# A graph attention layer with residual and normalisation: sums turned by plain transpositions, mask words of both halves transposed at once

## The chip, the cores and the metric

One core of one Trainium2 chip runs the whole program. The metric is the device time of one launch in microseconds. Before the change three runs took 946.24, 946.67 and 948.63 us; the median is 946.67. One further execution was profiled.

## The reference

`x` is 8192 x 128, `adj` is 8192 x 8192 of zeros and ones (268 MB as float32), `W` is 128 x 128 and `a` has 256 elements.

```python
Wh = x @ W
e_src, e_dst = Wh @ a[:128], Wh @ a[128:]
e = leaky_relu(e_src[:, None] + e_dst[None, :], 0.2)
mask = (adj > 0) | eye(N)
alpha = softmax(where(mask, e, -9e15), axis=1)
h = alpha @ Wh
out = layernorm(x + h)          # over the 128 features, eps 1e-5
```

## The kernel before, in words

Since the leaky relu has two linear pieces, a softmax numerator is the larger of two products of a row factor and a column factor. The kernel takes a factor out of each, so that a numerator is `min(max(rho[i], q[j]), mask[i, j])`: `rho` belongs to the row i, `q` to the source j, and the mask word is either zero or as large as can be. What is left of the column factor, `v[j]`, is multiplied into the projected features.

The 8192 target rows are cut into 16 groups (`NG`) of 512 (`GR`), and the 8192 sources into 64 tiles (`RT`) of 128. The output of a group is a sum over 64 tiles: `acc[feature, row] += whv[source, feature]^T pt[source, row]`, one matmul of 128x128 by 128x512 floats per tile, each recorded as two passes (`aggregate`, L907; the last group in two halves of 256 columns, `aggregate_half`, L916). The index `n = 64 g + t` counts all 1024 tiles.

`whv` holds 127 (`FD`) features and, as its 128th column, `v`, so that the same matmul also gives the softmax denominators. The 128th feature isn't summed at all: the features have been shifted by their mean over the columns of `W` (`w_mid`), so that the last one is minus the sum of the others, and the normalisation takes any shift of a whole row away again.

The mask: `adj` arrives in 128 slots of 512 rows x 1024 sources, 2 MB each, in four 512 KB pieces, two issued from SP's queue and two from ScalarE's. There are four buffers for it. ScalarE turns a slot into bytes (`mask(m)`, L422) in one of three buffers `mask_sb`. VectorE transposes these bytes as 32-bit words, four sources at a time, by blocks (`transpose_mask(w)`, L598): there are two words w for each slot m, the halves l = 0 and 1, and one transposed word serves four tiles. `mask_t` has two buffers. Where a word holds the group's own diagonal, VectorE ORs the identity into it (L604). Then it makes one `pt` per tile (`numerators`, L623; ten buffers).

At the end of a group ScalarE copies the sums out of PSUM (`take_sums`, L491, placed behind mask m with m % 8 == 3), and TensorE turns them from feature-major to row-major (`turn_sums`, L933, placed behind tile 8 of the next group): one matmul per 128 rows with the constant `turn`, which is the identity in 127 columns, -1 in each row of the 128th (the last feature) and the identity's last column as the 129th (the denominator). VectorE clamps the denominators (L680), inverts them (L686), multiplies and adds the residual (L694), takes the row statistics (L702, L708), and after ScalarE's square root inverts the deviation (L713) and makes the shift (L718). ScalarE writes the normalised rows, GpSimd stores them. The last group is handled in two halves, each with its own turning (p = 15 and p = 16 in `turn_sums`).

The order on each engine is written out by hand: VectorE's loop over n places a mask transpose at a fixed tile of each word, and the small operations for the group before at fixed tiles t = 20 to 24, 34 and 35. There is no planner. The beginning loads x (4 MB), transposes it in 16 steps on TensorE (L867), projects it (L875) and lets VectorE scale the result; the first slots of adj come at the same time.

A second path (`is_wide`) for inputs with a wide range of scores is not taken with these inputs.

Of the kernel before, what the change touches and what calls it, by code (L numbers as in the profile page):

```python
# [5 lines left out]
def gat_resnorm_kernel(nc: bass.Bass, x_dram: bass.AP, adj_dram: bass.AP, w_dram: bass.AP, a_dram: bass.AP,  # L6
                       out_dram: bass.AP):


# [5 lines left out]
    fp32 = mybir.dt.float32  # L15
    i32 = mybir.dt.int32
    u32 = mybir.dt.uint32
# [45 lines left out]
    RANGE = 40.0  # L63
    TINY = 1e-30
    LOW = -1e30
# [13 lines left out]
    with ctx:  # L79
# [7 lines left out]
        mask_sb = sb("mask_sb", [P, MB, LU, GR * K], u8)  # L87
        mask_t = sb("mask_t", [P, MT, GR], u32)
        rho = sb("rho", [P, 2, GR], fp32)
# [7 lines left out]
        ident = sb("ident", [P, P], fp32)  # L97
        turn = sb("turn", [P, D + 1], fp32)
        w_sb = sb("w_sb", [P, D], fp32)
        w_ext = sb("w_ext", [P, D + 1], fp32)  # L100
        a_row = sb("a_row", [P, 2, D], fp32)
        wa_prod = sb("wa_prod", [P, 2, D], fp32)
        w_mid = sb("w_mid", [P, 1], fp32)
        st = sb("st", [P, 2, RT], fp32)
        q = sb("q", [P, RT], fp32)
# [12 lines left out]
        shift2 = sb("shift2", [P, 1], fp32)  # L118
        den = sb("den", [P, K], fp32)
        rden = sb("rden", [P, K], fp32)  # L120
# [30 lines left out]
        w_x = whv.rearrange("p t d -> p (t d)")[:, 0:N].rearrange("p (k d) -> p k d", d=D)  # L151
        mask_bytes = [mask_t[:, k, :].bitcast(u8).rearrange("p (i k) -> p i k", k=K) for k in range(MT)]
        eye_bytes = eye[:, :, :].bitcast(u8).rearrange("p k (i l) -> p k i l", l=K)
# [28 lines left out]
        eye_ready = sem("eye_ready")  # L182
        turn_ready = sem("turn_ready")
        consts_ready = sem("consts_ready")
# [36 lines left out]
        turned_ready = sem("turned_ready")  # L221
        den_ready = sem("den_ready")
        rden_ready = sem("rden_ready")
# [338 lines left out]
        def _(dve):  # L562
            nc.vector.memset(rho_col[:, RT:P], 0.0)
            nc.vector.memset(eps_sb[:, :], EPS).then_inc(consts_ready, 1)

            dve.wait_ge(w_in, 16)
            nc.vector.reduce_sum(w_mid[:, :], w_sb[:, :], AX.X).then_inc(wmid_step, 1)
# [15 lines left out]
            last.then_inc(eye_ready, 1)  # L583
            nc.vector.tensor_copy(turn[:, 0:FD], ident[:, 0:FD])
            nc.vector.tensor_scalar(turn[:, FD:D], ident[:, FD:D], 1.0, None, ALU.subtract)
            nc.vector.tensor_copy(turn[:, D:D + 1], ident[:, FD:D]).then_inc(turn_ready, 1)

            def transpose_mask(w):

                g, c, h = w // (NC * H), w // H % NC, w % H  # L590
                m, l = w // LU, w % LU
                if w == 0:
                    dve.wait_ge(mask_half_ready, 1)
                else:
                    dve.wait_ge(mask_ready, m + 1)
                if w >= MT:
                    dve.wait_ge(pt_ready, (w - MT + 1) * K)
                nc.vector.transpose(mask_t[:, w % MT, :], mask_sb[:, m % MB, l, :].bitcast(u32)  # L598
                                    ).then_inc(mask_t_ready, 1)
                if g == c * H + h:  # L600
                    dve.wait_ge(mask_t_ready, w + 1)
                    if g == 0:
                        dve.wait_ge(eye_ready, 1)
                    nc.vector.tensor_tensor(mask_t[:, w % MT, :], mask_t[:, w % MT, :],  # L604
                                            eye.rearrange("p k i -> p (k i)"), ALU.bitwise_or).then_inc(diag_ready, 1)

            def numerators(n):

                g, t, w, k = n // RT, n % RT, n // K, n % K
                if k == 0:  # L610
                    dve.wait_ge(mask_t_ready, w + 1)
                    if g == w // H % NC * H + w % H:
                        dve.wait_ge(diag_ready, g + 1)
                if t == 0:
                    if g == 0:
                        dve.wait_ge(rho_first, 1)
                    else:
# [5 lines left out]
                nc.vector.scalar_tensor_tensor(out=pt[:, n % PR, :], in0=rho[:, g % 2, :], scalar=q[:, t:t + 1],  # L623
                                               in1=mask_bytes[w % MT][:, :, k], op0=ALU.max, op1=ALU.min
                                               ).then_inc(pt_ready, 1)
# [50 lines left out]

            def clear_denominators(p):
                tiles = tiles_of(p)
                dve.wait_ge(turned_ready, p + 1)
                nc.vector.tensor_scalar(den[:, span_of(p)].rearrange("p (b u) -> p b u", u=2),  # L680
                                        turned_tiles[:, tiles[0] // 2:(tiles[-1] + 1) // 2, :, D], TINY, None,
                                        ALU.max).then_inc(den_ready, 1)

            def invert_denominators(p):
                dve.wait_ge(den_ready, p + 1)
                nc.vector.reciprocal(rden[:, span_of(p)], den[:, span_of(p)]).then_inc(rden_ready, 1)  # L686

            def add_residual(p):
                g = group_of(p)
                dve.wait_ge(rden_ready, p + 1)  # L690
                if p > 0:
                    dve.wait_ge(o_ready, g)
                for a in tiles_of(p):
                    last = nc.vector.scalar_tensor_tensor(out=y[:, a, :], in0=turned_tiles[:, a // 2, a % 2, 0:D],  # L694
                                                          scalar=rden[:, a:a + 1], in1=x_sb[:, g, a, :],
                                                          op0=ALU.mult, op1=ALU.add)
                last.then_inc(y_ready, 1)

# [23 lines left out]
            for n in range(EARLY, TILES):  # L722
                numerators(n)

                if n % K == (0 if n >= RT else EARLY) and n // K + 1 < SLOTS * H:
                    transpose_mask(n // K + 1)
                g, t = n // RT, n % RT
# [14 lines left out]
                elif g > 0 and t == 20:  # L742
                    clear_denominators(g - 1)
                elif g > 0 and t == 21:
                    invert_denominators(g - 1)
                elif g > 0 and t == 22:
                    add_residual(g - 1)
                elif g > 0 and t == 23:
                    row_stats(g - 1)
                elif g > 0 and t == 24:  # L750
                    row_variances(g - 1)
                elif g > 0 and t == 34:
                    invert_std(g - 1)
                elif g > 0 and t == 35:
                    shifts(g - 1)
                elif g == LOOK and t == 40:
                    dve.wait_ge(wide_ready, 1)
                    is_wide = dve.value_load(wide[0:1, 0:1], min_val=0, max_val=1)
            for p in range(NG - 1, PARTS):
                clear_denominators(p)  # L760
                invert_denominators(p)
                add_residual(p)
                row_stats(p)
                row_variances(p)
# [91 lines left out]
        def _(pe):  # L856
# [13 lines left out]
            def project_x(t):  # L870
# [52 lines left out]
            def turn_sums(p):  # L923

                g = group_of(p)
                if g > 0:
                    pe.wait_ge(y_ready, g)
                else:
                    pe.wait_ge(turn_ready, 1)
# [84 lines left out]
```

## Time and profile before

| | us |
|---|---|
| median of three runs | 946.67 |
| profiled execution | 945.33 |
| its span on the core | 943.5 |
| TensorE matmuls busy | 925.2 (98%) |
| weight loads busy (beside the matmuls) | 453.3 (48%) |
| VectorE busy | 903.8 (96%) |
| ScalarE busy | 513.4 (54%) |
| GpSimd busy | 45.8 (5%) |

The granted clock was 0.997 of full speed over the span. Transfers moved 298 GB/s over the span, up to 350 in a fortieth of it, and adj's queues had work until about 890 us. A share of busy time is a mean over stages; what ends last in each stage is read from the waits.

In timelines a row gives start, duration, engine, line, operation, output<-input, and how many were merged; in brackets stands the idle time before it and what ended it. "x4" with 2.74 us means four instructions that overlap a little, from the first's start to the last's end. PEld rows are weight loads, which run beside the matmuls and show at what pace these follow each other.

### The profile page before, as it was taken

The page shows a single profiled execution, that of the slowest core. Times are in us where ns is not written, and L with a number is a line of the kernel's source. Part 1 is how long each engine was busy: PE and PEld are TensorE (multiplying, and loading weights), DVE is VectorE, ACT ScalarE, POOL GpSimd, SP SyncE. Part 2 cuts the span into 40 slices and gives each one's busy share as a digit, 9 for nine tenths or more (in the row PEclk, how much of TensorE's full clock was granted, in tenths as well). Part 3 has the DMA queues.
Part 4 walks back from the last instruction along what each step waited for, and adds up shares of the span by engine and source line. Part 5 has one row for each costly group of instructions (what it writes and reads, how often), then busy time and mean ns, then how long its engine had stood idle before and what let it go on. Part 6 is the DMA issues. An engine that isn't in the chain of part 4 may idle for free.

```text
span 943.5 us, 8404 instructions
## 1 busy us (share of the span) xinstructions
PE 925.2 (98%) x2513; PEld 453.3 (48%) x2513; DVE 903.8 (96%) x1621; ACT 513.4 (54%) x265; POOL 45.8 (5%) x94
## 2 busy tenths in 40 slices
PE   7899999999999999999999999999999999999996
PEld 6544444444444444444444444444444444444785
DVE  3799999999999999999999999999999999999995
ACT  3765474654637465463755646466463746546350
POOL 3000000000100000000000000000000000000000
PEclk9999999999999999999999999999999999999998
DMA  9999999999999999999999999999999999999800
GB/s 270 314 347 349 348 312 345 285 347 291 339 325 294 345 263 349 279 324 337 274 347 265 352 290 316 346 261 348 257 350 306 301 347 259 345 274 338 271 13 15
DMA packets 276420, 281.63 MB, mean 298 GB/s; under 512 B 10080, under 2 KB 272736, under 8 KB 276368
## 3 DMA queue, kind: packets, MB, share of 16 engines
q1 hardware_dynamic: 136496, 136.14, 50.1%
q10 hardware_dynamic: 136192, 135.55, 49.7%
q0 software_dynamic: 3680, 9.34, 2.9%
q8 instruction: 22, 0.36, 0.2%
q14 instruction: 30, 0.25, 0.1%
HBM read 276.76 MB, written 4.23 MB: 298 GB/s over the span
## 4 chain that ended last, share of the span: by engine, by line
PE 90%; DMA 6%; ACT 2%; DVE 1%; issue 1%; ACTq 0%; SPq 0%; DVEq 0%
PE acc L907 81%; DMA adj_sb<-in_adj_dram 5%; PE proj L916 3%; PE acc L916 3%; PE turned L933 2%; ACT mask_sb L422 1%; DMA x_sb<-in_x_dram 1%; PE proj L867 1%; PE proj L875 0%; PE turned L875 0%; ACTq L300 0%; ACT whv L455 0%; PE acc L886 0%; DVE whv L636 0%; DVE pt L623 0%
## 5 line engine op out<-in xcount | busy, mean ns | idle before, releaser
L907 PE MATMUL acc<-pt,whv 128*128 128x512 f32 x1920 | 828.2, 592 | 1.9 <-DVE pt L623 1.9
L623 DVE SCALAR_TENSOR_TENSOR pt<-rho,q,mask_t 128x512 f32<-128x512 f32 x1024 | 699.5, 735 | 8.3 <-PE acc L907 6.5
L907 PEld LDWEIGHTS acc<-pt,whv 128*128 128x128 f32 x1920 | 362.9, 190 | 455.8 <-issue 371.2
L422 ACT ACTIVATE mask_sb<-adj_sb 128x4096 uint8<-128x4096 int32 x127 | 456.0, 3610 | 152.7 <-DVE mask_t L598 108.3
L598 DVE STREAM_TRANSPOSE mask_t<-mask_sb 128x512 uint32<-128x512 uint32 x256 | 179.6, 701 | 0.0
L505 ACT ACTIVATE std<-mv,eps_sb 128x4 f32<-128x4 f32 (+1 forms) x17 | 5.0, 297 | 183.3 <-DVE mv L708 183.3
L385 POOL DMA_DIRECT2D out_dram<-o_sb x60 | 29.6, 499 | 527.7 <-ACT o_sb L513 527.7
L916 PE MATMUL proj<-pt,whv 128*128 128x256 f32 x128 | 37.1, 379 | 0.0
L916 PE MATMUL acc<-pt,whv 128*128 128x256 f32 x128 | 36.9, 379 | 0.0
L513 ACT ACTIVATE o_sb<-y,shift,rstd 128x128 f32<-128x128 f32 x61 | 25.2, 482 | 20.8 <-DVE shift L718 20.8
L916 PEld LDWEIGHTS acc<-pt,whv 128*128 128x128 f32 x128 | 24.2, 190 | 3.7 <-issue 0.5
L916 PEld LDWEIGHTS proj<-pt,whv 128*128 128x128 f32 x128 | 24.2, 190 | 3.3
L491 ACT COPY ht<-acc 128x512 f32<-128x512 f32 x15 | 8.8, 585 | 24.8 <-PE acc L907 24.8
L378 POOL DMA_DIRECT2D rho<-rho_dram x15 | 8.5, 570 | 274.0 <-DVE pt L623 269.0
L933 PEld LDWEIGHTS turned<-turn,ht 128*128 128x128 f32 x128 | 16.8, 191 | 9.7 <-issue 9.6
L933 PE MATMUL turned<-turn,ht 128*128 128x129 f32 x128 | 17.2, 276 | 2.3 <-ACT ht L491 1.7
L694 DVE SCALAR_TENSOR_TENSOR y<-turned,rden,x_sb 128x128 f32<-128x128 f32 x64 | 18.0, 341 | 0.1
L702 DVE BATCH_NORM_STATS2 stats<-y 128x6 f32<-128x128 f32 x64 | 13.9, 277 | 0.1
L867 PE MATMUL proj<-ident,x_sb 128*128 128x128 f32 x64 | 10.4, 292 | 3.1 <-DMA x_sb<-in_x_dram 3.1
L501 ACT COPY ht<-acc 128x256 f32<-128x256 f32 x1 | 0.4, 372 | 21.7 <-PE acc L916 21.7
L604 DVE TENSOR_TENSOR mask_t<-mask_t,eye 128x512 uint32<-128x512 uint32 x16 | 11.1, 692 | 0.5
L867 PEld LDWEIGHTS proj<-ident,x_sb 128*128 128x128 f32 x64 | 8.3, 153 | 4.5 <-DMA x_sb<-in_x_dram 3.5
(77 smaller groups left out, 111.1 us busy)
## 6 DMA issues: line engine op xcount, KB each, us to landing
adj_sb<-in_adj_dram ACTq DMA_DIRECT2D x256, 512.0 KB, 14.2
adj_sb<-in_adj_dram SPq DMA_DIRECT2D x256, 512.0 KB, 13.1
rho<-rho_dram POOLq DMA_DIRECT2D x15, 256.0 KB, 6.4
out_dram<-o_sb POOLq DMA_DIRECT2D x60, 64.0 KB, 5.3
x_sb<-in_x_dram SPq DMA_DIRECT2D x13, 128.0 KB, 9.0
x_sb<-in_x_dram POOLq DMA_DIRECT2D x11, 128.0 KB, 8.5
x_sb<-in_x_dram ACTq DMA_DIRECT2D x8, 128.0 KB, 9.0
out_dram<-o_sb SPq DMA_DIRECT2D x6, 32.0 KB, 1.7
```

What stands on the lines that cost most here:

```text
L385: pool.dma_start(out_rows[g // H, g % H, b], o_sb[quadrant(b), :, :].rearrange("p k d -> p (k d)")).then_inc(o_out, 16)
L422: nc.scalar.activation(words, bits, ACT.Relu, scale=MASK_SCALE).then_inc(mask_ready, 1)
L513: last = nc.scalar.activation(o_sb[:, a, :], y[:, a, :], ACT.Identity, bias=shift[:, a:a + 1], scale=rstd[:, a:a + 1])
L598: nc.vector.transpose(mask_t[:, w % MT, :], mask_sb[:, m % MB, l, :].bitcast(u32)).then_inc(mask_t_ready, 1)
L604: nc.vector.tensor_tensor(mask_t[:, w % MT, :], mask_t[:, w % MT, :], eye.rearrange("p k i -> p (k i)"), ALU.bitwise_or).then_inc(diag_rea ...
L623: nc.vector.scalar_tensor_tensor(out=pt[:, n % PR, :], in0=rho[:, g % 2, :], scalar=q[:, t:t + 1], in1=mask_bytes[w % MT][:, :, k], op0=AL ...
L694: last = nc.vector.scalar_tensor_tensor(out=y[:, a, :], in0=turned_tiles[:, a // 2, a % 2, 0:D], scalar=rden[:, a:a + 1], in1=x_sb[:, g, a ...
L702: last = nc.vector.bn_stats(stats[:, a, :], y[:, a, :])
L867: last = nc.tensor.transpose(tr[t % TR][:, k * P:(k + 1) * P], x_sb[:, t, k, :], ident[:, :])
L907: nc.tensor.matmul(acc[g % 2][:, :], whv[:, t, 0:D], pt[:, n % PR, :], start=t == 0, stop=t == RT - 1).then_inc(pt_used, 1)
L916: last = nc.tensor.matmul(last_ps[half][:, columns], whv[:, t, 0:D], pt[:, n % PR, columns], start=t == 0, stop=t == RT - 1)
L933: last = nc.tensor.matmul(turned_tiles[:, a // 2, a % 2, 0:D + 1], ht[:, a * P:(a + 1) * P], turn[:, :], start=True, stop=True)
```

## The change

- Sums are turned by `nc.tensor.transpose` with the identity, 128 x 128, in place of the matmul with `turn`; `turn` and its building go.
- The denominators come out as column 127 of the turned sums. They are inverted straight from PSUM; the clamp at 1e-30 goes.
- The last feature is no longer a column of the turning. The projection has one more column (`w_ext[:, 128] = 1`), which gives each row's sum of x; the residual operation handles 127 features and accumulates their sum per row (`y_sum`), and a new operation sets the 128th feature to the row sum of x minus that.
- The mask words of both halves of a slot are transposed by one instruction of 1024 words; `mask_t` is doubled. The pair for slot m+1 stands behind tile 8m+4 of the count n (before: the two words behind 8m+4 and 8m+8).
- In the beginning, slot 0's first half is transposed alone as before, its second half behind tile 3, slot 1's pair behind tile 6 and slot 2's behind tile 12 (before: words behind tiles 3, 7, 11, 15, ..., in all of group 0).

```diff
-        mask_t = sb("mask_t", [P, MT, GR], u32)
+        mask_t = sb("mask_t", [P, MT, LU, GR], u32)
-        turn = sb("turn", [P, D + 1], fp32)
+        y_sum = sb("y_sum", [P, K], fp32)
-        w_ext = sb("w_ext", [P, D + 1], fp32)
+        w_ext = sb("w_ext", [P, D + 2], fp32)
-        st = sb("st", [P, 2, RT], fp32)
+        st = sb("st", [P, 3, RT], fp32)
...
+            nc.vector.memset(w_ext[:, D + 1:D + 2], 1.0)
...
-            nc.vector.tensor_copy(turn[:, 0:FD], ident[:, 0:FD])
-            nc.vector.tensor_scalar(turn[:, FD:D], ident[:, FD:D], 1.0, None, ALU.subtract)
-            nc.vector.tensor_copy(turn[:, D:D + 1], ident[:, FD:D]).then_inc(turn_ready, 1)
-            def transpose_mask(w):
...
+            def transpose_mask(m):
+                words = mask_sb[:, m % MB, :, :].bitcast(u32)
+                if m >= MT:
+                    dve.wait_ge(pt_ready, (m - MT + 1) * TB)
+                if m == 0:
+                    dve.wait_ge(mask_half_ready, 1)
+                    nc.vector.transpose(mask_t[:, 0, 0, :], words[:, 0, :]).then_inc(mask_t_ready, 1)
+                else:
+                    dve.wait_ge(mask_ready, m + 1)
+                    nc.vector.transpose(mask_t[:, m % MT, :, :].rearrange("p l i -> p (l i)"),
+                                        words.rearrange("p l i -> p (l i)")).then_inc(mask_t_ready, LU)
...
+            def transpose_second_half():
+                dve.wait_ge(mask_ready, 1)
+                nc.vector.transpose(mask_t[:, 0, 1, :], mask_sb[:, 0, 1, :].bitcast(u32)).then_inc(mask_t_ready, 1)
...
-                                      wh_steps[t % 2][:, :, FD:FD + 2]).then_inc(scores_ready, 1)
+                                      wh_steps[t % 2][:, :, FD:FD + 3]).then_inc(scores_ready, 1)
...
-            def clear_denominators(p):
...
             def invert_denominators(p):
-                dve.wait_ge(den_ready, p + 1)
-                nc.vector.reciprocal(rden[:, span_of(p)], den[:, span_of(p)]).then_inc(rden_ready, 1)
+                dve.wait_ge(turned_ready, p + 1)
+                nc.vector.reciprocal(rden[:, span_of(p)].rearrange("p (b u) -> p b u", u=2),
+                                     turned_tiles[:, tiles[0] // 2:(tiles[-1] + 1) // 2, :, FD]).then_inc(rden_ready, 1)
...
-                    last = nc.vector.scalar_tensor_tensor(out=y[:, a, :], in0=turned_tiles[:, a // 2, a % 2, 0:D],
-                                                          scalar=rden[:, a:a + 1], in1=x_sb[:, g, a, :],
-                                                          op0=ALU.mult, op1=ALU.add)
-                last.then_inc(y_ready, 1)
+                    last = nc.vector.scalar_tensor_tensor(out=y[:, a, 0:FD], in0=turned_tiles[:, a // 2, a % 2, 0:FD],
+                                                          scalar=rden[:, a:a + 1], in1=x_sb[:, g, a, 0:FD],
+                                                          op0=ALU.mult, op1=ALU.add, accum_out=y_sum[:, a:a + 1])
+                last.then_inc(y_most_ready, 1)
+            def last_feature(p):
+                g = group_of(p)
+                dve.wait_ge(y_most_ready, p + 1)
+                nc.vector.tensor_tensor(y[:, span_of(p), FD], st[:, 2, g * K + tiles_of(p)[0]:g * K + tiles_of(p)[-1] + 1],
+                                        y_sum[:, span_of(p)], ALU.subtract).then_inc(y_ready, 1)
...
-                if n % K == (0 if n >= RT else EARLY) and n // K + 1 < SLOTS * H:
-                    transpose_mask(n // K + 1)
+                if n == EARLY:
+                    transpose_second_half()
+                elif n % TB == (K if n > TB else TB - 2) and n // TB + 1 < MASKS:
+                    transpose_mask(n // TB + 1)
...
-                    clear_denominators(g - 1)
+                    invert_denominators(g - 1)
-                    invert_denominators(g - 1)
+                    add_residual(g - 1)
-                    add_residual(g - 1)
+                    last_feature(g - 1)
...
-                    last = nc.tensor.matmul(wh_steps[t % 2][:, k, 0:D + 1], xt[t % XT][:, k * P:(k + 1) * P],
+                    last = nc.tensor.matmul(wh_steps[t % 2][:, k, 0:D + 2], xt[t % XT][:, k * P:(k + 1) * P],
...
-                    last = nc.tensor.matmul(turned_tiles[:, a // 2, a % 2, 0:D + 1], ht[:, a * P:(a + 1) * P],
-                                            turn[:, :], start=True, stop=True)
+                    last = nc.tensor.transpose(turned_tiles[:, a // 2, a % 2, 0:P], ht[:, a * P:(a + 1) * P], ident[:, :])
```

## Rows read from the trace of the kernel before

**Rows 1.** One group's window: length, busy PE, PEld, DVE, ACT, POOL, clock, DMA, GB/s.

```profile
439.04:494.86 55.83, 55.83 (x138) 25.21 (x136) 55.12 (x98) 31.03 (x14) 2.54 (x5) 1.00 1.08 312
```

**Rows 2.** Waits from 106 to 930 us: who for whom, total us, times, longest.

```profile
ACT mask_sb L422 <- DVE mask_t L598: 108.3, 48, 3.6
PEld acc L907 <- DVE pt L623: 72.5, 303, 0.2
...
DVE pt L623 <- PE acc L907: 6.5, 19, 0.7
```

**Rows 3.** Timeline of the weight loads where the sums of a group are turned.

```profile
495.29 0.86 PEld L933 LDWEIGHTS turned<-turn,ht 128*128 128x128 f32 x7 [0.24 <-issue]
496.07 0.30 PEld L907 LDWEIGHTS acc<-pt,whv 128*128 128x128 f32 x2
```

**Rows 4.** Timeline of the weight loads ahead of the first turning.

```profile
101.71 0.19 PEld L907 LDWEIGHTS acc<-pt,whv 128*128 128x128 f32 x1 [0.24 <-issue]
104.40 0.74 PEld L933 LDWEIGHTS turned<-turn,ht 128*128 128x128 f32 x6 [2.50 <-issue]
```

**Rows 5.** Timeline of ScalarE and of its DMA queue (ACTq) up to the first turning.

```profile
38.05 3.60 ACT L422 ACTIVATE mask_sb<-adj_sb 128x4096 uint8<-128x4096 int32 x1
...
98.67 3.62 ACT L422 ACTIVATE mask_sb<-adj_sb 128x4096 uint8<-128x4096 int32 x1 [3.17 <-DMA adj_sb<-in_adj_dram]
98.68 4.98 ACTq L300 DMA_DIRECT2D adj_sb<-in_adj_dram  x2
103.70 0.58 ACT L491 COPY ht<-acc 128x512 f32<-128x512 f32 x1 [1.41 <-PE acc L907]
```

**Rows 6.** Timeline of the weight loads in the projection: transpositions, then matmuls.

```profile
18.02 0.47 PEld L867 LDWEIGHTS proj<-ident,x_sb 128*128 128x128 f32 x4
18.46 0.97 PEld L875 LDWEIGHTS proj<-w_ext,ht 128*128 128x128 f32 x8
```

**Rows 7.** Groups of instructions over the execution: busy us, mean ns, idle before.

```profile
L867 PE MATMUL proj<-ident,x_sb 128*128 128x128 f32 x64 | 10.4, 292 | 3.1 <-DMA x_sb<-in_x_dram 3.1
```

**Rows 8.** Timeline of VectorE within one group.

```profile
499.47 0.12 DVE L680 TENSOR_SCALAR den<-turned 128x4 f32<-128x4 f32 x1
499.51 0.73 DVE L623 SCALAR_TENSOR_TENSOR pt<-rho,q,mask_t 128x512 f32<-128x512 f32 x1
...
500.89 1.12 DVE L694 SCALAR_TENSOR_TENSOR y<-turned,rden,x_sb 128x128 f32<-128x128 f32 x4
501.93 0.74 DVE L623 SCALAR_TENSOR_TENSOR pt<-rho,q,mask_t 128x512 f32<-128x512 f32 x1
...
524.63 0.70 DVE L598 STREAM_TRANSPOSE mask_t<-mask_sb 128x512 uint32<-128x512 uint32 x1
525.26 2.70 DVE L623 SCALAR_TENSOR_TENSOR pt<-rho,q,mask_t 128x512 f32<-128x512 f32 x4
527.87 0.70 DVE L598 STREAM_TRANSPOSE mask_t<-mask_sb 128x512 uint32<-128x512 uint32 x1
```

**Rows 9.** Timeline of VectorE in the beginning: a product with its read-out.

```profile
8.31 0.29 DVE L575 CUSTOM_DVE_ANT_0 wa_prod<-w_sb,a_row 128x128 f32<-128x128 f32 x1 [3.23 <-DMA a_row<-in_L_gnn_a_dram]
8.53 0.08 DVE L575 DVE_READ_ACCUMULATOR2_ANT w_ext<- 128x1 f32 x1
8.53 0.28 DVE L575 CUSTOM_DVE_ANT_0 wa_prod<-w_sb,a_row 128x128 f32<-128x128 f32 x1
```

**Rows 10.** Timeline of VectorE in the beginning: tiles 4 to 7.

```profile
40.63 2.74 DVE L623 SCALAR_TENSOR_TENSOR pt<-rho,q,mask_t 128x512 f32<-128x512 f32 x4
```

**Rows 11.** Timeline of ScalarE at the end.

```profile
934.83 0.29 ACT L505 ACTIVATE std<-mv,eps_sb 128x2 f32<-128x2 f32 x1 [3.15 <-DVE mv L708]
935.14 0.37 ACT L501 COPY ht<-proj 128x256 f32<-128x256 f32 x1
```

**Rows 12.** The chain that ended last, its end: start us, us, what.

```profile
936.38 0.17 DVE den L680
...
936.58 0.18 DVE rden L686
```

More of the change, by code:

```diff
@@ L63, in gat_resnorm_kernel @@
     RANGE = 40.0
-    TINY = 1e-30
     LOW = -1e30
@@ L118, in gat_resnorm_kernel @@
         shift2 = sb("shift2", [P, 1], fp32)
-        den = sb("den", [P, K], fp32)
         rden = sb("rden", [P, K], fp32)
@@ L151, in gat_resnorm_kernel @@
         w_x = whv.rearrange("p t d -> p (t d)")[:, 0:N].rearrange("p (k d) -> p k d", d=D)
-        mask_bytes = [mask_t[:, k, :].bitcast(u8).rearrange("p (i k) -> p i k", k=K) for k in range(MT)]
+        mask_bytes = [mask_t[:, k % MT, k // MT, :].bitcast(u8).rearrange("p (i k) -> p i k", k=K)
+                      for k in range(MT * LU)]
         eye_bytes = eye[:, :, :].bitcast(u8).rearrange("p k (i l) -> p k i l", l=K)
@@ L182, in gat_resnorm_kernel @@
         eye_ready = sem("eye_ready")
-        turn_ready = sem("turn_ready")
+        y_most_ready = sem("y_most_ready")
         consts_ready = sem("consts_ready")
@@ L221, in gat_resnorm_kernel @@
         turned_ready = sem("turned_ready")
-        den_ready = sem("den_ready")
         rden_ready = sem("rden_ready")
@@ L583, in _ @@
             last.then_inc(eye_ready, 1)
-            nc.vector.tensor_copy(turn[:, 0:FD], ident[:, 0:FD])
-            nc.vector.tensor_scalar(turn[:, FD:D], ident[:, FD:D], 1.0, None, ALU.subtract)
-            nc.vector.tensor_copy(turn[:, D:D + 1], ident[:, FD:D]).then_inc(turn_ready, 1)
-            def transpose_mask(w):
-                g, c, h = w // (NC * H), w // H % NC, w % H
-                m, l = w // LU, w % LU
-                if w == 0:
+            def transpose_mask(m):
[3 more added lines that the diff above has]
+                if m == 0:
                     dve.wait_ge(mask_half_ready, 1)
+                    nc.vector.transpose(mask_t[:, 0, 0, :], words[:, 0, :]).then_inc(mask_t_ready, 1)
                 else:
                     dve.wait_ge(mask_ready, m + 1)
[L596 to L601, printed above, removed]
+                    nc.vector.transpose(mask_t[:, m % MT, :, :].rearrange("p l i -> p (l i)"),
+                                        words.rearrange("p l i -> p (l i)")).then_inc(mask_t_ready, LU)
+                g, c = m // NC, m % NC
+                if g // H == c:
+                    dve.wait_ge(mask_t_ready, m * LU + (1 if m == 0 else LU))
                     if g == 0:
                         dve.wait_ge(eye_ready, 1)
-                    nc.vector.tensor_tensor(mask_t[:, w % MT, :], mask_t[:, w % MT, :],
-                                            eye.rearrange("p k i -> p (k i)"), ALU.bitwise_or).then_inc(diag_ready, 1)
+                    own = mask_t[:, m % MT, g % H, :]
+                    nc.vector.tensor_tensor(own, own, eye.rearrange("p k i -> p (k i)"),
+                                            ALU.bitwise_or).then_inc(diag_ready, 1)
+            def transpose_second_half():
+                dve.wait_ge(mask_ready, 1)
+                nc.vector.transpose(mask_t[:, 0, 1, :], mask_sb[:, 0, 1, :].bitcast(u32)).then_inc(mask_t_ready, 1)
             def numerators(n):
@@ L623, in numerators @@
                 nc.vector.scalar_tensor_tensor(out=pt[:, n % PR, :], in0=rho[:, g % 2, :], scalar=q[:, t:t + 1],
-                                               in1=mask_bytes[w % MT][:, :, k], op0=ALU.max, op1=ALU.min
+                                               in1=mask_bytes[w // LU % MT + w % LU * MT][:, :, k], op0=ALU.max, op1=ALU.min
                                                ).then_inc(pt_ready, 1)
@@ L675, in span_of_t, with invert_denominators @@
                 nc.vector.reduce_max(off_p[:, :], off[:, :], AX.X).then_inc(offp_ready, 1)
-            def clear_denominators(p):
+            def invert_denominators(p):
                 tiles = tiles_of(p)
                 dve.wait_ge(turned_ready, p + 1)
[L680 to L684, printed above, removed]
-                dve.wait_ge(den_ready, p + 1)
-                nc.vector.reciprocal(rden[:, span_of(p)], den[:, span_of(p)]).then_inc(rden_ready, 1)
+                nc.vector.reciprocal(rden[:, span_of(p)].rearrange("p (b u) -> p b u", u=2),
+                                     turned_tiles[:, tiles[0] // 2:(tiles[-1] + 1) // 2, :, FD]).then_inc(rden_ready, 1)
             def add_residual(p):
@@ L759, in _ @@
             for p in range(NG - 1, PARTS):
-                clear_denominators(p)
                 invert_denominators(p)
                 add_residual(p)
+                last_feature(p)
                 row_stats(p)
@@ L928, in turn_sums @@
                 else:
-                    pe.wait_ge(turn_ready, 1)
                     pe.wait_ge(wh_taken, NX)
```

## The prediction

> **What bounds the kernel now.** I read the busy shares by window first, then the waits, then the engines' own timelines at the places that the diff touches. Once the aggregation runs, the work repeats with one group of 64 source tiles as its period. From one turning of sums to the next the window is 55.83 us long; TensorE is busy for all of it, VectorE for 55.12 us, ScalarE for 31.03 us, and the granted clock is 1.00 [rows 1]. A full busy column of TensorE proves little by itself, so the waits decide: between 106 and 930 us no matmul is listed as waiting, and the weight loads that follow a `pt` never wait longer than 0.2 us, which is their regular gap; VectorE waits for TensorE to free a `pt` buffer (6.5 us in 19 waits), and ScalarE waits for VectorE's mask transposes (108.3 us in 48) [rows 2]. The order is thus TensorE, VectorE close behind (0.7 us per group), then ScalarE and the transfers. TensorE's weight loads show what its period is made of: a load of 0.19 us and 0.24 before it, so a pass of 512 columns takes 0.43 us (0.429 over many), and 64 tiles of two passes take 54.93 us; of the eight passes that turn the sums seven take 0.78 us (495.29 to 496.07), 0.111 each, so eight take 0.89 us [rows 3]. Sum: 55.82 us, the window.
>
> The beginning has another limit. The first turning starts at 104.40 us, although its predecessor's last pass was issued at 101.71 and needs 0.43 us: TensorE stands idle for 2.26 us [rows 4]. It waits for ScalarE's copy of the sums (103.70 us), which is queued behind mask 11 (98.67 us, after 3.17 us of waiting for adj) and behind the issue of the next adj load, which held ScalarE's queue for 4.98 us from 98.68 to 103.66 [rows 5]. So the time at which group 0's sums are turned is set by the transfer of adj, not by TensorE or VectorE.
>
> The end is a chain: the last half of the sums, copy, turning, VectorE's small operations, store [rows 11, 12].
>
> **The change part by part.**
>
> *Turning by transposition (TensorE).* Before, each of the four tiles of a group is a matmul of 128x129 floats, two passes; after, one transposition. The kernel already has float transpositions of 128x128 on the same engine: in the projection, four of them take 0.44 us from the first load to the next matmul's, 0.11 each, and they stand between matmuls without a gap [rows 6]. A transposition is thus one pass where the matmul is two. A turning falls from 0.89 to 0.44 us; 15 turnings of four tiles lie inside TensorE's unbroken stream, so 15 x 0.45 = 6.75 us. The turning of the first half of the last group (two tiles) also stands in the stream: 0.22 us. That of the second half is a link of the last chain: 0.22 us. Bounds for one transposition: above, 0.29 us, the duration of one alone if nothing overlapped [rows 7]; below, half of the 0.11, since no row shows less. I take 0.11, the same shape and engine and the same neighbours.
>
> The Trainium skill, "TensorE: Matmul & The Clock Gate", section Terms, says that the transpose mode is four times as fast for FP32. By that a turning would fall from 0.89 to 0.22 us and the sum below would be 3.5 us larger. The rows show a factor of two here; it stays a rival.
>
> *Does the period follow TensorE down?* It becomes 55.83 - 0.45 = 55.38 us if VectorE can keep to it; so VectorE's work per group has to be added up. It is 55.12 us now [rows 1].
> - Merged mask transposes: 16 of 512 words become 8 of 1024. One of 512 lasts 0.70 us but the next instruction starts after 0.63. The rate per element I take from an operation in two sizes: 128 wide, 0.26 us apart (1.04 for four), 512 wide, 0.65 apart (2.61 for four), which is 1.02 ns per element [rows 8]. So one of 1024 is 0.63 + 0.52 = 1.15 us, and a pair saves 0.11, a group 0.9. Upper bound: two whole durations, 1.40 us, that is 1.1 us more per group than now.
> - The clearing of the denominators goes; four numerators' neighbours show that it took 0.04 us of VectorE's queue (499.47 to 499.51) [rows 8]. The last feature comes, an operation on 128x4: between 0.04 and 0.1, I take 0.07.
> - The residual now also accumulates its row sum. VectorE reads such a sum out in an instruction of its own, 0.08 us long, yet a 128-wide product with its read-out is 0.22 us from start to start, no more than the residual's 0.26 without one [rows 8, 9]. I take 0.03 each, 0.12 per group; ends 0 and 0.08 each.
>
> Sum: 55.12 - 0.9 - 0.04 + 0.07 + 0.12 = 54.4 us, below 55.38. VectorE stays the second, with 1.0 us of slack per group where it has 0.7 now. With every term at its upper end it is 55.12 + 1.1 - 0.04 + 0.1 + 0.32 = 56.6 us, over the period of before.
>
> *Waits that the change adds or moves.* The last feature waits for the residual's read-out and the row statistics wait for it; a whole numerator stands between each two, as between their predecessors now, so nothing is queued for long behind either in the stream. The pair transpose needs mask m+1 at the tile where its first half is needed now (the fifth of eight), and it frees ScalarE's mask buffer four tiles earlier, 3.4 us; ScalarE's waits for it (108.3 us) shrink, which no one waits for. TensorE's wait for y_ready is for the group before, long past.
>
> *The beginning.* Building `turn` (three small operations) goes; VectorE waits for the first projection there, so it is worth nothing. One column more in the projection is 130 against 129 columns: under 0.1 us over all. In group 0 the pair transpose of mask 1 moves from after tile 7 to after tile 6, that is to 40.63 + 3 x 0.67 = 42.6 us [rows 10], and mask 1 is ready at 38.05 + 3.60 = 41.65 [rows 5]: a margin of 1 us. Mask 2 is then wanted before tile 13, three tiles earlier than now; the longer transpose ahead of tile 13 delays that tile by some 1 us, and VectorE's eight tiles with one transpose instead of two then come 0.3 us faster than now, so TensorE is back to where it was before the group ends. Should it come late to the first turning, it has 2.26 us in hand; should it come early, it waits longer for the copy, since adj sets that [rows 4, 5]. I take 0 for the beginning. Ends: -2.26 us (the wait gone) and +2 us (the copy later by a third of a slot of adj).
>
> *The end.* In VectorE's last chain the clearing takes 0.20 us, from 936.38 to 936.58 [rows 12], and goes; the last feature, dependent on what is just ahead of it, takes as much; the read-out adds up to 0.1. For the first half of the last group the same 0.1 counts, since the copy of the second half (935.14) is queued on ScalarE behind that half's standard deviation (934.83, 0.29 long) and follows it within 0.02 us [rows 11]. Together +0.2 us.
>
> **The sum.** -6.75 - 0.22 - 0.22 + 0.2 + 0 = -7.0 us. The profiled execution took 945.33 us (span 943.5 and 1.8 around it), so 938.3 for such a one; the runs' median stands 1.34 us higher, 946.67, so 939.7 us is what I predict. Its own range is 938.5 to 941.
>
> **The rivals** (times on the scale of the median).
> 1. *VectorE takes the end: slower.* If a 1024-word transpose costs more than two of 512 and the read-outs take their 0.08, VectorE needs up to 56.6 us per group, and 15 groups cost (56.6 - 55.83) x 15 = 12 us more: 958. It decides from 55.83, which a pair transpose of some 1.31 us reaches (0.05 x 8 + 0.32 + 0.06 over 55.12, less 0.04). For it: VectorE has only 0.7 us to spare now. Against: nothing in the trace has a fixed cost that grows with length.
> 2. *VectorE binds in part.* Between 55.38 and 55.83 per group half of the gain is lost: 943. It needs a pair transpose no cheaper than two.
> 3. *Transpositions don't overlap.* At 0.29 us each [rows 7] a turning is 1.17 us, 0.28 longer than now: 15 x 0.28 + 2 x 0.14 + 0.2 = 4.7 us more, 951.3: slower. Against it stand the 0.44 us for four [rows 6]. The Trainium skill, "TensorE: Matmul & The Clock Gate", section Part 4: PE-mode transpose, gives about 275 ns for one in a kernel's context, dominated by access latency; at that price the time would be 950.2, an estimate from its figure. The trace has the same duration and shows that it is latency, passed through while the next one runs.
> 4. *Four times as fast*: a turning at half of 0.44 us gives a further 3.5 us, 936.2.
> 5. *The beginning moves.* The copy that TensorE waits for comes when adj lets it. All of the wait gone: 937.4; the copy 2 us later, because VectorE stands in order on a mask that is not there yet and so frees mask buffers late: 941.7.
>
> That the passes saved are hidden anyway, so that the time stays, would need a wait of TensorE on something else in the stream; the rows show none, and it is part of rival 2.
>
> **How the numbers follow.** Forecast 0.74; rival 1 0.03; rival 2 0.05; rival 3 0.03; rival 4 0.04; rival 5 0.06 early and 0.05 late. About 0.3%, 2.8 us, can be told from no change. Faster by more than that: the forecast, rival 4, both of 5 and half of 2, 0.91; within it 0.03; slower 0.06. The range from 937.0 to 942.0 leaves out rivals 1, 3 and 4, half of 2, and a twentieth for the forecast's spread from run to run (the runs before lie within 2.4 us).
>
> **What would show it.** Right: from one turning to the next 55.38 us, a turning's four loads 0.44 us, no TensorE wait on `pt` after the first turning, VectorE at 54.4 us per window, and the first turning at 104.4 us behind the copy. Wrong: weight loads waiting for `pt` past 106 us (rivals 1 and 2; the pair transpose's step tells which), a turning over 0.89 us (rival 3), or a first turning more than 1 us away from 104.4 (rival 5).

## The result, and the profile after

Five runs of the changed kernel took 938.01 to 941.13 us, median 938.81, beside 946.24 for the kernel before: ratio 0.9923, 95% interval 0.9904 to 0.9943. The forecast was 939.7; the change measured is -7.4 us where -7.0 was worked out. In part of the executions in the experiments below, of the kernel before too, the whole took up to 16% longer; in the traces of such ones the transfers fall from about 310 to about 260 GB/s from some group on, and only the stretch ahead of that is read.

The window of one group in the kernel after, with columns as in [rows 1]:

```profile
437.38:492.75 55.37, 55.37 (x134) 24.76 (x133) 54.70 (x94) 30.93 (x14) 2.55 (x5) 1.00 1.09 313
```

The period is 55.37 us, 0.46 less than before, and TensorE still fills it. Its waits from 106 to 925 us, to set against [rows 2]:

```profile
PEld acc L914 <- DVE pt L626: 86.2, 361, 0.2
ACT mask_sb L421 <- DMA adj_sb<-in_adj_dram: 86.1, 42, 3.4
...
DVE pt L626 <- PE acc L914: 7.7, 29, 0.5
...
ACT mask_sb L421 <- DVE mask_t L595: 5.3, 2, 2.7
```

No matmul waits in that stretch, and a load behind `pt` never for longer than its regular gap. VectorE still waits for TensorE. What moved is ScalarE: its 108.3 us of waiting for mask transposes are 5.3, since VectorE takes both halves of a slot at once and frees ScalarE's mask buffer four tiles earlier, and it now waits for adj instead. Nobody waits for ScalarE there, so that is worth nothing.

The weight loads of a turning in the kernel after [rows 3 before]:

```profile
492.75 0.14 PEld L939 LDWEIGHTS turned<-ident,ht 128*128 128x128 f32 x1 [0.24 <-issue]
493.18 0.36 PEld L939 LDWEIGHTS turned<-ident,ht 128*128 128x128 f32 x3 [0.29 <-issue]
493.50 0.30 PEld L914 LDWEIGHTS acc<-pt,whv 128*128 128x128 f32 x2
```

Three of the four transpositions take 0.32 us (493.18 to 493.50), 0.11 each; there are four of them where there were eight passes of 0.11.

VectorE's part of the change, in the same group of the kernel after [rows 8 before]:

```profile
497.43 0.14 DVE L683 RECIPROCAL rden<-turned 128x4 f32<-128x4 f32 x1
497.50 0.71 DVE L626 SCALAR_TENSOR_TENSOR pt<-rho,q,mask_t 128x512 f32<-128x512 f32 x1
498.13 0.34 DVE L692 SCALAR_TENSOR_TENSOR y<-turned,rden,x_sb 128x127 f32<-128x127 f32 x1
498.39 0.08 DVE L692 DVE_READ_ACCUMULATOR y<-turned,rden,x_sb 128x1 f32 x1
498.39 0.35 DVE L692 SCALAR_TENSOR_TENSOR y<-turned,rden,x_sb 128x127 f32<-128x127 f32 x1
...
499.21 0.75 DVE L626 SCALAR_TENSOR_TENSOR pt<-rho,q,mask_t 128x512 f32<-128x512 f32 x1
499.87 0.16 DVE L701 TENSOR_TENSOR y<-st,y_sum 128x4 f32<-128x4 f32 x1
499.94 0.75 DVE L626 SCALAR_TENSOR_TENSOR pt<-rho,q,mask_t 128x512 f32<-128x512 f32 x1
...
512.27 1.24 DVE L595 STREAM_TRANSPOSE mask_t<-mask_sb 128x1024 uint32<-128x1024 uint32 x1
513.43 5.35 DVE L626 SCALAR_TENSOR_TENSOR pt<-rho,q,mask_t 128x512 f32<-128x512 f32 x8
```

The pair transpose lasts 1.24 us and the next instruction starts after 1.16. The four residuals take 1.08 us (498.13 to 499.21), 0.27 each with the read-out in them. The last feature takes 0.07 of the queue.

The first turning in the kernel after, weight loads and then ScalarE [rows 4 and 5 before]:

```profile
102.41 0.19 PEld L914 LDWEIGHTS acc<-pt,whv 128*128 128x128 f32 x1 [0.24 <-issue]
105.51 0.42 PEld L939 LDWEIGHTS turned<-ident,ht 128*128 128x128 f32 x4 [2.90 <-issue]
```

```profile
99.07 3.62 ACT L421 ACTIVATE mask_sb<-adj_sb 128x4096 uint8<-128x4096 int32 x1 [3.08 <-DMA adj_sb<-in_adj_dram]
99.08 5.69 ACTq L299 DMA_DIRECT2D adj_sb<-in_adj_dram  x2
104.81 0.59 ACT L490 COPY ht<-acc 128x512 f32<-128x512 f32 x1 [2.12 <-issue]
```

The wait for the copied sums is there as before, 2.67 us beyond the last pass's 0.43. This execution began 0.8 us later (first aggregate at 36.87 us against 36.07; the other traces lie between 34.97 and 37.03).

Where the profiled executions' 6.1 us went (span 943.5 to 937.4): up to the first turning +1.11; from there to the turning of the last group's first half, with fifteen turnings between, -6.85 (827.72 to 820.87 us); from there to the end -0.40 (11.42 to 11.02).

### The profile page after: what moved, and what is told of

The parts are those of the page before. It is cut to its first block, busy times and chain, and to the rows that moved or that the text cites. A ratio compares the mean times of both kernels' runs of the same rounds, so it can differ in the third digit from the quotient of the medians.

```text
span 937.4 us, 8084 instructions
## 1 busy us (share of the span) xinstructions
PE 918.1 (98%) x2449; PEld 446.7 (48%) x2449; DVE 896.4 (96%) x1556; ACT 511.9 (55%) x265; POOL 45.8 (5%) x94
## 4 chain that ended last, share of the span: by engine, by line
PE 89%; DMA 6%; ACT 2%; DVE 1%; issue 1%; ACTq 0%; SPq 0%; DVEq 0%
PE acc L914 81%; DMA adj_sb<-in_adj_dram 5%; PE acc L923 3%; PE proj L923 3%; ACT mask_sb L421 1%; PE turned L939 1%; DMA x_sb<-in_x_dram 1%; PE proj L882 1%; PE proj L874 0%; PE turned L882 0%; ACTq L299 0%; ACT whv L454 0%; PE acc L893 0%; DVE whv L639 0%; DVE pt L626 0%
## 5 line engine op out<-in xcount | busy, mean ns | idle before, releaser
L421 ACT ACTIVATE mask_sb<-adj_sb 128x4096 uint8<-128x4096 int32 x127 | 455.9, 3610 | 113.8 <-DMA adj_sb<-in_adj_dram 108.3
L595 DVE STREAM_TRANSPOSE mask_t<-mask_sb 128x1024 uint32<-128x1024 uint32 x127 | 157.6, 1241 | 0.0
L692 DVE SCALAR_TENSOR_TENSOR y<-turned,rden,x_sb 128x127 f32<-128x127 f32 x64 | 18.6, 345 | 0.1
L939 PEld LDWEIGHTS turned<-ident,ht 128*128 128x128 f32 x64 | 7.9, 141 | 10.9 <-issue 10.7
L939 PE MATMUL turned<-ident,ht 128*128 128x128 f32 x64 | 9.8, 274 | 2.7 <-ACT ht L490 2.1
```

The costliest lines, as they stand in the source:

```text
L421: nc.scalar.activation(words, bits, ACT.Relu, scale=MASK_SCALE).then_inc(mask_ready, 1)
L595: nc.vector.transpose(mask_t[:, m % MT, :, :].rearrange("p l i -> p (l i)"), words.rearrange("p l i -> p (l i)")).then_inc(mask_t_ready, LU)
L692: last = nc.vector.scalar_tensor_tensor(out=y[:, a, 0:FD], in0=turned_tiles[:, a // 2, a % 2, 0:FD], scalar=rden[:, a:a + 1], in1=x_sb[:, ...
L939: last = nc.tensor.transpose(turned_tiles[:, a // 2, a % 2, 0:P], ht[:, a * P:(a + 1) * P], ident[:, :])
```

## The experiments

**The turning alone** (the mask words transposed as before).

```diff
...
-                elif n % TB == (K if n > TB else TB - 2) and n // TB + 1 < MASKS:
-                    transpose_mask(n // TB + 1)
...
+                if n % K == (0 if n >= RT else EARLY) and n // K + 1 < SLOTS * H:
+                    transpose_mask(n // K + 1)
```

> The changed kernel with the mask words transposed as before (one half at a time, 512 words each, the old places). Theory A, the gain is the TensorE passes saved in the turning: from one turning to the next 55.37 us as in the changed kernel, VectorE at about 55.2 us of that and still second, time about 7 us under before (939). Theory B, the gain comes from VectorE's relief by the merged mask transposes: without them VectorE sets the pace at its old 55.8 us per group and the time stays at 946. In between (942 to 944) would mean that VectorE's old load leaves too little room for the shorter period.

> The turning by transposition with the mask words transposed as before, for an undisturbed time. Theory A: 939, since its trace had periods of 55.37 us with VectorE busy for 55.34 of them; that busy column leaves VectorE no room, so a few tenths per group less gain are possible: 939 to 941. Theory B: 946.

All twelve executions of this kernel took 1007 to 1051 us, with transfers at 265 GB/s between 500 and 900 us in both traces, so its time over the whole isn't known. Whether the unmerged masks have a part in that isn't known either: beside the first six, 21 of 29 executions of the kernel before took over 1000 us too, but none of the 24 of the next two kernels. The periods are undisturbed up to 436 us in one trace and up to 381 in the other. One window of the first, columns as in [rows 1]:

```profile
325.54:380.92 55.38, 55.38 (x134) 24.71 (x133) 55.34 (x102) 30.50 (x14) 2.55 (x5) 1.00 1.10 313
```

The turnings follow each other by 55.37 us over five groups in the one trace and four in the other, the same as in the changed kernel. Theory B (VectorE's relief brings the gain) wanted 55.8. These periods alone don't rule it out, since the buffers of `pt` can hide a VectorE that is a little too slow for some groups (the run with three additions below shows that). VectorE's own pace does. It has no wait in that stretch, and its transposes behind tile 40 of two groups in a row start 55.03 us apart:

```profile
239.23 0.70 DVE L594 STREAM_TRANSPOSE mask_t<-mask_sb 128x512 uint32<-128x512 uint32 x1
...
294.26 0.71 DVE L594 STREAM_TRANSPOSE mask_t<-mask_sb 128x512 uint32<-128x512 uint32 x1
```

The other groups give 55.03 to 55.05. So VectorE needs 0.33 us less per group than TensorE and gets ahead of it, and would keep to the shorter period without the merged transposes. Its full busy column (55.34 of 55.38 us) only says that it is still filling the ten buffers and doesn't wait. In the kernel before, the same distance, in groups without a wait of VectorE, is 54.98 us, 0.14 less than its busy column of 55.12 [rows 1]:

```profile
129.03 0.71 DVE L598 STREAM_TRANSPOSE mask_t<-mask_sb 128x512 uint32<-128x512 uint32 x1
...
184.01 0.69 DVE L598 STREAM_TRANSPOSE mask_t<-mask_sb 128x512 uint32<-128x512 uint32 x1
```

**The masks alone** (the kernel before with the merged transposes; sums turned by the matmul).

```diff
...
-                if n % K == (0 if n >= RT else EARLY) and n // K + 1 < SLOTS * H:
-                    transpose_mask(n // K + 1)
+                if n == EARLY:
+                    transpose_second_half()
+                elif n % TB == (K if n > TB else TB - 2) and n // TB + 1 < MASKS:
+                    transpose_mask(n // TB + 1)
```

> The kernel before with the merged mask transposes and their new places alone; sums still turned by the matmul with two passes. Theory A: from one turning to the next 55.83 us as before, VectorE waits some 0.8 us more per group for free pt buffers, time 946 (no change). Theory B: most of the gain is here, 940 or less.

Median 945.72 us of 12, ratio 1.0000 (0.9985 to 1.0016): no change. A window, and VectorE's wait from 106 to 930 us:

```profile
441.70:497.52 55.82, 55.82 (x137) 25.21 (x136) 54.63 (x91) 30.82 (x14) 2.55 (x5) 1.00 1.08 312
```

```profile
DVE pt L630 <- PE acc L916: 16.5, 36, 2.0
```

TensorE's period is that of before, and what VectorE saved became waiting: 16.5 us where it was 6.5 [rows 2], 2.3 of them right behind the first turning.

**The turning twice.** Each transposition is issued twice in a row.

```diff
-                for a in tiles_of(p):
+                for a in [a for a in tiles_of(p) for _ in range(2)]:
```

> The changed kernel with each transposition of the turning issued twice in a row (same output). Theory A: a turning takes 0.88 us again, 0.44 more, so 15 x 0.44 + 0.22 + 0.22 = 7.0 us over the changed kernel, 945.8. Theory B, or TensorE having room in the period: under 2 us more. A transposition that costs more than the 0.11 us from load to load would show as more than 7 us.

Median 945.15 us of 12, ratio 0.9988 (0.9972 to 1.0005). The weight loads of a turning:

```profile
494.55 0.14 PEld L939 LDWEIGHTS turned<-ident,ht 128*128 128x128 f32 x1 [0.24 <-issue]
494.98 0.80 PEld L939 LDWEIGHTS turned<-ident,ht 128*128 128x128 f32 x7 [0.29 <-issue]
495.74 0.30 PEld L914 LDWEIGHTS acc<-pt,whv 128*128 128x128 f32 x2
```

Four more passes take 0.44 us more, the period is 55.81, and 6.3 us of the gain are gone while VectorE's side is the changed one in full. With the two runs ahead of it this shows the cause: the time follows the number of passes in the turning, 0.11 us each, four fewer in each of 15 turnings.

**How much room VectorE has.** One or three more additions of 128x512 per group, of which nothing is used (here with three).

```diff
+        spare = sb("spare", [P, 3, GR], fp32)
...
+                elif g > 0 and t in (42,46,53,):
+                    nc.vector.tensor_tensor(spare[:, t % 3, :], x_sb[:, 0, :, :].rearrange("p k d -> p (k d)"),
+                                            x_sb[:, 1, :, :].rearrange("p k d -> p (k d)"), ALU.add)
```

> The changed kernel with one more VectorE addition of 128x512 floats per group (0.61 us from start to start) whose result nobody uses. Counting steps, VectorE needs 54.4 us of the 55.37 and has 1.0 to spare; counting the busy column, 54.7, 0.65 to spare. By either it fits: no change, 938.8, period 55.37. If VectorE already set the pace: 15 x 0.61 = 9 us more.

> Three such additions per group, 1.83 us. By the sum of steps VectorE is then 0.85 us per group over TensorE's period: 15 x 0.85 = 13 us more, 951 to 952, period 56.2 us. By the busy column 1.2 us over: 17 to 18 us more, 956. If VectorE had much more room than either says: no change.

With one: 938.08 us (ratio to before 0.9918, 0.9893 to 0.9942), period 55.37: free. With three: 949.79 us (1.0048, 1.0029 to 1.0066), a loss of 11.0 us on the changed kernel. A window with three, and one addition in its place:

```profile
493.70:550.07 56.37, 55.98 (x134) 24.40 (x132) 56.34 (x97) 31.03 (x14) 2.54 (x5) 1.00 1.08 311
```

```profile
521.94 0.68 DVE L761 TENSOR_TENSOR spare<-x_sb 128x512 f32<-128x512 f32 x1
522.54 1.41 DVE L627 SCALAR_TENSOR_TENSOR pt<-rho,q,mask_t 128x512 f32<-128x512 f32 x2
```

Here VectorE sets the pace: 56.37 us less three times 0.60 is 54.57 us of its own work per group. So the changed kernel leaves it 0.80 us, between the forecast's 1.0 and the idle part of the busy column (0.67). The loss is 2 us under what was expected though the period is longer, since the ten `pt` buffers have to run empty first: from one turning to the next it is 55.00 us and twice 55.37, as in the changed kernel, then 55.50, and only then 56.37, while VectorE's transposes behind tile 40 are 56.37 us apart from the first group on.

**The first turning later.** Only the first turning moves, from behind tile 8 of group 1 to behind tile 12.

```diff
-                elif n // RT > 0 and n % RT == 8:
+                elif n // RT > 0 and n % RT == (12 if n // RT == 1 else 8):
```

> The changed kernel with the first turning alone moved from behind tile 8 of group 1 to behind tile 12. In the changed kernel TensorE stands idle for 2.7 us ahead of the first turning, since ScalarE's copy of the sums comes at 104.8 us behind an adj load's issue. Theory A, that wait is lost time and nothing behind it is as late: 2.7 us less, 936.1. Rival: adj's transfers limit the stretch as a whole, so that TensorE waits for masks a little later instead: 938.8, no change.

> The same kernel as in the run before of this name (first turning behind tile 12 of group 1), for an undisturbed time. Theory A, TensorE's 2.7 us of waiting for the copied sums is lost time: some 2.7 us under the changed kernel, 936. Rival, adj limits the stretch as a whole and the wait comes back behind the first turning: 938.8.

The ratio to the kernel before is 0.9964 (0.9902 to 1.0027) the first time and 0.9935 (0.9882 to 0.9988) the second; neither tells this kernel from the changed one (0.9923). Six of the 24 executions stayed under 938 us and took 935.2 to 937.2, but they are picked by their time, so a gain over the whole is likely and not shown. The beginning can be read from the traces. The weight loads at the first turning, second trace:

```profile
105.77 0.19 PEld L914 LDWEIGHTS acc<-pt,whv 128*128 128x128 f32 x1 [0.24 <-issue]
106.20 0.14 PEld L939 LDWEIGHTS turned<-ident,ht 128*128 128x128 f32 x1 [0.24 <-issue]
```

The wait is gone, and no other took its place: from the first aggregate to the second turning it is 121.34 us (36.80 to 158.14) against 123.64 in the changed kernel (36.87 to 160.51), 2.3 us less of the 2.67. The first trace of this kernel has 121.35. Adj thus did not limit the stretch, only the copy queued behind its issue did.

**The order in the beginning.** The first turning stands behind tile 14, slot 2's pair is transposed behind tile 15, and the span of t (five small operations of VectorE) is taken behind tile 21; in a second version, shown here, it is taken behind tile 38, with its transposition on TensorE behind tile 46.

```diff
-                elif n % TB == (K if n > TB else TB - 2) and n // TB + 1 < MASKS:
+                elif n % TB == (TB - 1 if n == 2 * TB - 1 else TB - 2 if n < TB else K) and n != TB + K and n // TB + 1 < MASKS:
...
-                elif g == 0 and t == 12:
+                elif g == 0 and t == 38:
...
+                elif n == 46:
                     pe.wait_ge(offp_ready, 1)
...
-                elif n // RT > 0 and n % RT == 8:
+                elif n // RT > 0 and n % RT == (14 if n // RT == 1 else 8):
```

> The first turning behind tile 14, slot 2's pair of mask words transposed behind tile 15 instead of 12, and the span of t (five small operations, 0.8 us) behind tile 21 instead of 12. In the changed kernel tile 13 is the last for which TensorE has to wait for VectorE in group 0 (51.4 us); with these 2 us of VectorE's work out of the way it can start some 0.9 us earlier. Theory A, TensorE's stream is unbroken from there to the end, so what is won ahead of it stays: 0.9 us under the kernel with the first turning alone moved, 935. Rival, adj's arrival sets the beginning: no change against that kernel, 936.

> As the kernel x6_start_order, but the span of t is taken behind tile 38 of group 0, with its transposition on TensorE behind tile 46 and its spread maximum behind tile 54. In x6 that span stood behind tile 21, where VectorE was 0.05 us ahead of TensorE, and cost TensorE 0.78 us at tiles 21 and 22; from the first tile of group 0 to the first turning's successor the stream took 120.00 us there, 120.48 with the first turning alone moved, 122.79 in the changed kernel. Theory A (what is won ahead of TensorE's unbroken stream stays): 119.2 us for that stretch, 3.5 us under the changed kernel, 935.3. Rival (adj sets the beginning): no less than x5, 936.3.

> The same kernel as x7_start_order2, for undisturbed times of the whole. Its first trace had 119.56 us from the first tile of group 0 to the tile behind the second turning (122.78 in the changed kernel, 120.48 with the first turning alone moved). Theory A, the stream behind is unbroken, so these 3.2 us stay: 935.5 to 936, about 1.1% under before. Rival: given back later, 938 to 939.

The six executions of the first version took 954 to 979 us and ten of the twelve of the second 957 to 1012, so the time of neither over the whole is known; the two others of the second took 936.20 and 936.44 us. The traces' beginnings can be read. In the first version the span stands where VectorE has no lead, and TensorE waits for it (weight loads):

```profile
54.73 0.19 PEld L914 LDWEIGHTS acc<-pt,whv 128*128 128x128 f32 x1 [0.24 <-issue]
55.30 0.47 PEld L914 LDWEIGHTS acc<-pt,whv 128*128 128x128 f32 x2 [0.38 <-DVE pt L626]
56.78 0.30 PEld L914 LDWEIGHTS acc<-pt,whv 128*128 128x128 f32 x2 [1.00 <-DVE pt L626]
```

In the second, the first aggregate starts at 36.70 us and the second turning at 157.12: 120.42 us (in its other trace too), 3.2 us less than in the changed kernel where 3.5 was expected. That this beats it over the whole is likely and not shown. The changed kernel itself, once more beside these:

> The changed kernel once more, beside the next ones on the same chip: 938 to 940, period 55.37 us.

Three of the six executions took 937.1 to 941.3 us, the others 952 to 956; by the three the ratio to the kernel before is 0.9917 (0.9888 to 0.9946), and the period is 55.37 us: as the first time. One thing differs in this trace. Behind the first turning TensorE's granted clock is 0.50 (1.2 GHz, the lower of its two levels) for 3.41 us, and the weight loads there follow each other by 0.86 us instead of 0.43 (columns of the window as in [rows 1]):

```profile
105.17:108.58 3.41, 3.41 (x6) 1.38 (x5) 2.17 (x4) 3.34 (x1) 0.00 (x0) 0.50 1.10 348
```

```profile
106.06 0.33 PEld L914 LDWEIGHTS acc<-pt,whv 128*128 128x128 f32 x1 [0.52 <-DVE pt L626]
106.92 0.33 PEld L914 LDWEIGHTS acc<-pt,whv 128*128 128x128 f32 x1 [0.52 <-issue]
```

From the first aggregate to the second turning it takes 125.26 us (36.14 to 161.40), 1.6 more than the 123.64 above. TensorE had stood idle for the copied sums just before. Of the nine traces with that wait, this one and that of the masks alone (0.50 from 105.70 to 109.11) show the lower clock there; of the five in which the first turning is moved, none does. Whether the wait brings it on isn't shown.

## Why the prediction was right

- *TensorE sets the period, and a transposition is one pass of 0.11 us.* Right, and shown by three runs: passes alone give 55.37, merged masks alone 55.83, passes doubled 55.81. The forecast was 55.38. The Trainium skill, "TensorE: Matmul & The Clock Gate", section Terms, has the transpose mode four times as fast for FP32; the runs show a factor of two against the plain matmul of this shape, one pass of 0.11 us against two. The 275 ns in the section "Part 4: PE-mode transpose" of the same page of the Trainium skill are near the duration of one (292 ns in [rows 7], 274 in the kernel after), not its pace.
- *VectorE stays second.* Right, with 54.4 us forecast and 54.57 measured by loading it until it set the pace; that the two lie so close is in part luck, since errors cancelled. The single steps came out as taken: the pair transpose 1.16 us (1.15), the residual with read-out 0.27 (0.29), the last feature 0.07 (0.07). But the sum started from the busy column, 55.12, where VectorE's pace before was 54.98, and it took the merged transposes to save 0.9 where they save 0.5. A pair saves 0.10 us on the transposes, 0.8 per group, and loses 0.04 on the numerators, 0.3 per group, which the sum took as unchanged: eight of them take 5.26 us from start to start (513.43 to the next transpose at 518.69), where twice four took 5.22 [rows 8]. The numerators themselves are no slower. In both kernels the first one behind a transpose steps by 0.63 us and each further one by 0.66 (the four and the eight give both), and there are half as many first ones now. With these, 54.98 - 0.5 - 0.04 + 0.07 + 0.04 is 54.55 us. VectorE had 0.80 us to spare, so this decided nothing.
- *The beginning is worth nothing.* Right within 0.3 us for the first trace: the first turning waits for the copy as before, and from the first aggregate to the second turning it is 123.64 us where it was 123.83 (36.07 to 159.90), with 0.45 saved in the turning. But in the second trace it is 125.26, by a lower granted clock behind that wait, for which the forecast had no term. The end given for the wait gone, -2.26 us, agrees with the run that removed it (-2.3). One sign was badly chosen: the first turning came at 105.51 us, more than 1 us from 104.4, which was to speak for rival 5; counted from the first aggregate it came after 68.64 us, before after 68.33. And the 0.3 us by which eight tiles of VectorE were to come faster is 0.1 by the prediction's own price of a pair; nothing hung on it.
- *The margins at the mask waits.* VectorE took slot 1's pair at 43.44 us in the trace after, and no wait for a mask is listed.
- *The end.* Forecast 0.24 us less, measured 0.40. The size that was off is VectorE's small operations: from the turned sums to the row statistics it takes 1.07 us now (927.01 to 928.08 and 930.13 to 931.20) where it took 1.03 and 1.04 (932.99 to 934.02 and 936.38 to 937.42), so 0.03 is added, not 0.1. ScalarE's copy of the second half (929.18) stands right behind the first half's deviation, as worked out, and the chain that ended last runs through both. But the second half's last matmul ends only at 929.13, so that order costs 0.04 us at most:

```profile
926.99 0.02 issue
927.01 0.18 DVE rden L683
927.19 0.02 issue
927.22 0.64 DVE y L692 x4
927.86 0.02 issue
927.88 0.17 DVE y L701
...
928.88 0.29 ACT std L504
929.18 0.37 ACT ht L500
```

- *What the merged masks are for.* The prediction gave them no gain and a margin, and that is what they measured: alone nothing, and with the turning 0.80 us of room per group where it would be 0.33 without them. The stretch that could be read needs no more than that 0.33; over the whole it isn't shown.

## What to carry to other kernels

When one engine has no wait in the whole stream, count its instructions in the repeated part and price each at the distance from start to start among the same neighbours, not at its duration; the gain is that number times the periods, and nothing else in the change matters to the time until the next engine's sum reaches the new period. Work taken off the second engine is worth nothing by itself; it counts only where that engine's own pace would pass the new period, which here (55.04 us against 55.37) it didn't. An engine's own pace is the distance between the same instruction in two groups in a row, taken where the engine doesn't wait. A wait of the bounding engine at one place in the beginning, 2.3 us here, can be worth as much as a third of such a change, and moving the waiting instruction four tiles back removed it from the beginning; that the whole is shorter by as much is likely and not shown.

## What the runs showed that was not expected

An engine's busy column is no exact measure of how much more it can take. Where VectorE waits now and then, the instruction ahead counts with its whole duration (0.75 us) instead of its step (0.66), so the column of 54.70 us stood for 54.57 of work, and 0.67 us of idle time for 0.80 of room. Where it is still filling its buffers, the column is full and there is room all the same: 55.34 of 55.38 us with the turning alone, for 55.04 of work. The step of an instruction depends on what stands ahead of it, 0.63 us for a numerator behind a transpose and 0.66 for the others, so half as many transposes also meant half as many short steps. Why the first step is shorter wasn't tested. And a stream with ten buffers hides an overload for a while: three groups at TensorE's own pace passed before the period of 56.37 us showed.
